# The second layer's experts: slot lists from one-hot matrices, gathered block rows, and weighted results added into the output

### What does this kernel compute?

```python
def _L1_ffn_ref(x, gamma, beta, Wr, br, W1, b1, W2, b2):   # x [3125, 256], E = 8, K = 2, H = 512
    mu = jnp.mean(x, axis=-1, keepdims=True)
    var = jnp.mean(jnp.square(x - mu), axis=-1, keepdims=True)
    xn = (x - mu) * jax.lax.rsqrt(var + EPS) * gamma + beta
    logits = jnp.einsum('bsd,de->bse', xn, Wr) + br
    top_vals, top_idx = jax.lax.top_k(logits, K)
    w = jax.nn.softmax(top_vals, axis=-1)
    w_full = jnp.einsum('bsk,bske->bse', w, jax.nn.one_hot(top_idx, E, dtype=w.dtype))
    y = jnp.zeros(x.shape[:-1] + (DOUT,), x.dtype)
    for e in range(E):
        h = jax.nn.gelu(jnp.einsum('bsd,dh->bsh', xn, W1[e]) + b1[e], approximate=False)
        y_e = jnp.einsum('bsh,hd->bsd', h, W2[e]) + b2[e]
        y = y + y_e * w_full[..., e, None]
    return y
...
    x = x + _L1_gnn_ref(xn, src, dst, edge_type_8, ...) + _L1_mix_ref(xn[None], ...)[0]
    x = x + _L1_ffn_ref(_layernorm(x, axis=-1)[None], ...)[0]
    return x
```

### What was edited?

The slot table in DRAM and its filling are gone. The output array gets 128 more rows, and the host drops them. The normalised nodes go to a DRAM table `xn` group by group, and the nodes themselves go straight to the output; the expert weights are loaded behind both. Each pair's slot is split into a block and a row. One-hot matrices of both, one of them multiplied by the node's number and by the pair's weight, are multiplied on TensorE in 50 accumulating matmuls, which gives for each slot its node and its weight. A block's rows are gathered from `xn` by GpSimd, six blocks ahead. VectorE multiplies a block's result by its slots' weights, and GpSimd adds it into the output by an indirect DMA with an add. Each of these DMAs waits until the one before it has landed, since two blocks can hold the same node. The router's logits go into one PSUM bank, with the bias as a third matmul. The diff, cut to its core:

```diff
@@ constants @@
+AHEAD = 6
@@ relations @@
-            sp.wait_ge(empty_ready, RING_T)
-            for s in range(RING_T):
-                sp.dma_start(K.slots.rearrange("(a s p) d -> p a s d", s=RING_T, p=BLOCK)[:, :, s, :],
-                             empty[:, s:s + 1, :].broadcast_to([BLOCK, SLOT_BLOCKS // RING_T, ROW])).then_inc(K.slots_empty, 16)
...
-            own = K.own_v
-            own.eng = v
-            own.link(nc.vector.memset(empty, 0.0))
-            own.link(nc.vector.tensor_copy(K.nrm[:, 4:5], K.parti[:]))
-            for s in range(RING_T):
-                nc.vector.tensor_scalar(empty[:, s, D:ROW].bitcast(I32), K.nrm[:, 4:5], float(2 * N + s * BLOCK), None, ALU.add).then_inc(empty_ready, 1)
@@ experts1 @@
+    in_block = G[:P, 0:2 * NT * SLOT_BLOCKS].rearrange("p (c j) -> p c j", j=SLOT_BLOCKS)
+    ids_weights = K.X[:P].rearrange("p t d -> p (t d)")[:, 0:2 * NT * 2 * SLOT_BLOCKS].rearrange("p (c a j) -> p c a j", a=2, j=SLOT_BLOCKS)
+    in_row = K.XTraw[:P, 0:2 * NT * BLOCK].rearrange("p (c j) -> p c j", j=BLOCK)
+    rows = K.XTraw[:, 0:TURN * D].rearrange("p (s d) -> p s d", s=TURN)
@@ sync @@
+            for lo, hi in PARTS:
+                sp.dma_start(K.out3[lo:hi], K.X[lo:hi]).then_inc(x_kept, 16)
+            for g in range(NG):
+                sp.wait_ge(xs_ready, g + 1)
+                for lo, hi in PARTS:
+                    sp.dma_start(K.xn3[lo:hi, g * GRP:(g + 1) * GRP, :], bufs[g % 2][lo:hi]).then_inc(xn_out[g % 2], 16)
             for dst, src in big:
                 sp.dma_start(dst, src).then_inc(loaded_big, 16)
-            sp.wait_ge(scattered, scattered_base + 16 * 2 * NT)
-            for u in range(TURN):
-                sp.dma_start(rows[u], block_of(K.slots, u)).then_inc(rows_in[u], 16)
-            with sp.Fori(1, TURNS) as i:
-                for u in range(TURN):
-                    sp.wait_ge(stored[u], i * 16)
-                    sp.dma_start(rows[u], block_of(K.slots, i * TURN + u)).then_inc(rows_in[u], 16)
-            for u in range(TURN):
-                sp.wait_ge(stored[u], 16 * TURNS)
-            for g in range(NG):
-                for k in range(2):
-                    for lo, hi in PARTS:
-                        sp.dma_start(ys_node[lo:hi, k, g * GRP:(g + 1) * GRP, :],
-                                     K.node_ys[k * N:(k + 1) * N, :].rearrange("(p t) d -> p t d", t=NT)[lo:hi, g * GRP:(g + 1) * GRP, :]
-                                     ).then_inc(ys_in[g], 16)
-            for g in range(NG):
-                sp.wait_ge(out_ready, GRP * (g + 1))
-                for lo, hi in PARTS:
-                    sp.dma_start(K.out3[lo:hi, g * GRP:(g + 1) * GRP, :], K.X[lo:hi, g * GRP:(g + 1) * GRP, :]).then_inc(out_stored, 16)
-            sp.wait_ge(out_stored, 16 * NG * len(PARTS))
+            sp.wait_ge(added, 16 * SLOT_BLOCKS)
@@ gpsimd @@
-            pool.wait_ge(rows_kept, NG)
-            pool.wait_ge(K.slots_empty, 16 * RING_T)
-
-            for k in range(2):
-                pool.wait_ge(slots_ready, k + 1)
-                pool.wait_ge(ids_ready, k + 1)
-                for t in range(NT):
-                    nc.gpsimd.indirect_dma_start(K.slots, bass.IndirectOffsetOnAxis(ap=slot_i[:, k, t:t + 1], axis=0),
-                                                 rows_node[:, t, :], None).then_inc(scattered, 16)
-            with pool.Fori(0, TURNS) as i:
-                for u in range(TURN):
-                    hold(pool, K, y_out, i * TURN + u + 1)
-                    nc.gpsimd.indirect_dma_start(K.node_ys, bass.IndirectOffsetOnAxis(ap=rows[u][:, D:ROW].bitcast(I32), axis=0),
-                                                 K.ys[:, u % RING_T, :], None).then_inc(stored[u], 16)
+            for b in range(2):
+                pool.wait_ge(xn_out[b], 16 * len(PARTS) * len(range(b, NG, 2)))
+            pool.wait_ge(x_kept, 16 * len(PARTS))
+            pool.wait_ge(table_ready, 1)
+
+            def gather(j):
+                nc.gpsimd.indirect_dma_start(rows[:, j % TURN, :], None, K.xn, bass.IndirectOffsetOnAxis(ap=from_i[:, j:j + 1], axis=0)
+                                             ).then_inc(rows_in[j % TURN], 16)
+            for j in range(AHEAD):
+                gather(j)
+            for j in range(SLOT_BLOCKS):
+                if j + AHEAD < SLOT_BLOCKS:
+                    if j + AHEAD >= TURN:
+                        pool.wait_ge(rowT_psum, j + AHEAD - TURN + 1)
+                    gather(j + AHEAD)
+                pool.wait_ge(y_out, j + 1)
+                if j > 0:
+                    pool.wait_ge(added, j * 16)
+                nc.gpsimd.indirect_dma_start(K.out, bass.IndirectOffsetOnAxis(ap=to_i[:, j:j + 1], axis=0),
+                                             K.ys[:, j % RING_T, :], None, compute_op=ALU.add).then_inc(added, 16)
@@ tensor @@
+            def logits(t):
+                pe.wait_ge(xt_free, t + 1)
+                lg = PS[:P, 4, t * E8:(t + 1) * E8]
+                for k in range(DK):
+                    nc.tensor.matmul(lg, K.xTs[:, t % GRP, k, :], wr[:, k, :], start=k == 0, stop=False)
+                nc.tensor.matmul(lg, K.ones[0:1, 0:P], br, start=False, stop=True).then_inc(lg_psum, 1)
+            for t in range(NT):
+                if t % GRP == 0:
+                    pe.wait_ge(xs_ready, t // GRP + 1)
+                if t >= 4:
+                    pe.wait_ge(xt_free, t - 3)
+                for k in range(DK):
+                    last_k = nc.tensor.transpose(PS[:, t % 4, k * P:(k + 1) * P], bufs[t // GRP % 2][:P, t % GRP, k * 128:(k + 1) * 128], K.ident[:P, :P])
+                last_k.then_inc(xt_psum, 1)
+                if t >= 2:
+                    logits(t - 2)
+            logits(NT - 2)
+            logits(NT - 1)
...
+            for c in range(2 * NT):
+                if c % NT == 0:
+                    pe.wait_ge(onehots_ready, c // NT + 1)
+                last_c = nc.tensor.matmul(PS[:, 6, 0:2 * SLOT_BLOCKS], in_row[:, c, :], ids_weights[:, c].rearrange("p a j -> p (a j)"),
+                                          start=c == 0, stop=c == 2 * NT - 1)
+            last_c.then_inc(table_psum, 1)
+            pe.wait_ge(experts_ready, 1)
@@ vector @@
-                nc.vector.tensor_copy(slot_i[:, k, :], slotf).then_inc(slots_ready, 1)
-                v.wait_ge(slots_ready, k + 1)
+                link(nc.vector.tensor_copy(slot_i[:, k * NT:(k + 1) * NT], slotf))
+            link(nc.vector.tensor_scalar(blk_i, slot_i, 7, None, ALU.logical_shift_right))
+            link(nc.vector.tensor_scalar(rowin_i, slot_i, BLOCK - 1, None, ALU.bitwise_and))
+            link(nc.vector.tensor_copy(blkf, blk_i))
+            link(nc.vector.tensor_copy(rowinf, rowin_i))
+            v.wait_ge(exp_gives, 1)
+            link(nc.vector.tensor_scalar(m1, ee, 1.0, None, ALU.add))
+            link(nc.vector.reciprocal(w2[:, 0:NT], m1))
+            link(nc.vector.tensor_tensor(w2[:, NT:2 * NT], w2[:, 0:NT], ee, ALU.mult))
+
+            over_blocks = lambda c: c.unsqueeze(2).broadcast_to([P, 2 * NT, SLOT_BLOCKS])
+            link(nc.vector.tensor_tensor(in_block, over_blocks(blkf), rowf[:P, 0:SLOT_BLOCKS].unsqueeze(1).broadcast_to([P, 2 * NT, SLOT_BLOCKS]), ALU.is_equal))
+            v.wait_ge(x_kept, 16 * len(PARTS))
+            link(nc.vector.tensor_tensor(ids_weights[:, :, 0, :], in_block, over_blocks(id2), ALU.mult))
+            link(nc.vector.tensor_tensor(ids_weights[:, :, 1, :], in_block, over_blocks(w2), ALU.mult))
+            for k in range(2):
+                half = slice(k * NT, (k + 1) * NT)
+                nc.vector.tensor_tensor(in_row[:, half, :], rowinf[:, half].unsqueeze(2).broadcast_to([P, NT, BLOCK]),
+                                        rowf[:P].unsqueeze(1).broadcast_to([P, NT, BLOCK]), ALU.is_equal).then_inc(onehots_ready, 1)
...
+            v.wait_ge(table_psum, 1)
+            link(nc.vector.tensor_copy(found, PS[:, 6, 0:SLOT_BLOCKS]))
+            link(nc.vector.tensor_scalar(from_i, found, -1.0, 0.0, ALU.add, ALU.max))
+            link(nc.vector.tensor_scalar(empty, found, 0.0, partf, ALU.is_equal, ALU.mult))
+            link(nc.vector.tensor_scalar(to_f, found, 0.0, float(N + 1), ALU.is_equal, ALU.mult))
+            link(nc.vector.tensor_tensor(to_f, to_f, empty, ALU.add))
+            link(nc.vector.scalar_tensor_tensor(to_i, found, -1.0, to_f, ALU.add, ALU.add))
+            v.sem_inc(table_ready, 1)
+            link(nc.vector.tensor_copy(wslot, PS[:, 6, SLOT_BLOCKS:2 * SLOT_BLOCKS]))
...
-            def result(i, u):
-
-                e = expert_of(i * TURN + u)
-                hold(v, K, y_psum, i * TURN + u + 1)
-                if u >= RING_T:
-                    hold(v, K, stored[u - RING_T], i * 16 + 16)
-                elif not (isinstance(i, int) and i == 0):
-                    hold(v, K, stored[u + RING_T], i * 16)
+            def result(j, u, early):
+
+                e = expert_of(j)
```

(158 more changed lines are left out.)

### Where does the old version spend its time?

How to read it: one execution, slowest core, us unless ns; L and a number is a source line. 1 busy time by engine, 2 the same in 40 slices (tenths; PEclk the granted TensorE clock), 3 DMA queues, 4 the chain that set the end, 5 groups by cost and what they waited for, 6 DMA issues and landing times. The chain is left out here.

```text
span 3120.6 us, 29867 instructions
## 1 busy us (share of the span) xinstructions
PE 1178.1 (38%) x4890; PEld 801.2 (26%) x4891; DVE 1264.1 (41%) x2768; ACT 467.2 (15%) x1463; POOL 1761.6 (56%) x1821
## 2 busy tenths in 40 slices
PE   4570890000554006988982011000008300042994
PEld 3120560000222005973451001000004100042994
DVE  7533433333444355551223343333334433550223
ACT  3230110000111003532221011000001000321441
POOL 3777777777677751000027777777776776325331
PEclk9685555555677557998996555555556555555997
DMA  7666665666566641009456666566665655232225
GB/s 237 209 206 204 212 209 201 213 212 208 174 212 207 202 132 38 0 0 192 145 166 207 202 211 209 201 213 212 210 204 183 209 204 194 58 135 81 70 70 152
DMA packets 182444, 530.92 MB, mean 170 GB/s; under 512 B 70387, under 2 KB 88063, under 8 KB 153293
## 3 DMA queue, kind: packets, MB, share of 16 engines
q1 hardware_dynamic: 90258, 284.94, 26.0%
q0 software_dynamic: 92144, 245.53, 26.0%
HBM read 264.20 MB, written 266.05 MB: 170 GB/s over the span
## 5 line engine op out<-in xcount | busy, mean ns | idle before, releaser
L357 POOL DMA_INDIRECT G<-htab,index_sb x808 | 774.0, 958 | 662.8 <-DMA index_sb<-index 406.3
L357 POOL DMA_INDIRECT G<-btab,index_sb x808 | 773.8, 958 | 270.7 <-issue 244.4
L370 DVE SCALAR_TENSOR_TENSOR G<-G,keep 128x256 f32<-128x256 f32 x808 | 392.3, 486 | 594.3 <-DMA G<-htab,index_sb 548.5
L370 DVE SCALAR_TENSOR_TENSOR G<-G,pen 128x256 f32<-128x256 f32 x808 | 392.2, 485 | 591.8 <-DMA G<-btab,index_sb 546.5
L1183 PE MATMUL PS<-arena,xTs 128*125 128x512 f32 x400 | 178.5, 602 | 14.7 <-ACT arena L1155 14.7
L1336 PE MATMUL PS<-ident,arena 128*128 128x128 f32 x1 | 0.5, 477 | 452.8 <-DVE arena L1371 452.8
L1592 POOL DMA_INDIRECT node_ys<-ys,XT x56 | 68.7, 1226 | 150.3 <-DVE ys L1830 150.3
L612 PE MATMUL PS<-arena 128*128 128x256 f32 x8 | 3.7, 635 | 334.8 <-DVE nrm L667 334.8
L1336 PEld LDWEIGHTS PS<-ident,arena 128*128 128x128 f32 x1 | 0.2, 183 | 453.0 <-DVE arena L1371 453.0
L387 PE MATMUL PS<-ident,G 128*128 128x128 f32 x4 | 1.3, 434 | 298.8 <-DVE G L370 298.8
L1697 PE MATMUL PS<-xTs,G 128*128 128x128 f32 x896 | 110.7, 278 | 0.1
(11 more groups left out here) (355 smaller groups left out, 2225.0 us busy)
## 6 DMA issues: line engine op xcount, KB each, us to landing
hist<-G SPq DMA_DIRECT2D x202, 1024.0 KB
htab<-arena SPq DMA_DIRECT2D x25, 896.0 KB
G<-btab,index_sb POOLq DMA_INDIRECT x808, 2.9
G<-htab,index_sb POOLq DMA_INDIRECT x808, 2.9
arena<-in_ffn_W_dram SPq DMA_DIRECT2D x2, 4096.0 KB
slots<-ys SPq DMA_DIRECT2D x4, 1799.0 KB, 34.8
XT<-slots SPq DMA_DIRECT2D x56, 128.5 KB, 2.1
arena<-node_ys SPq DMA_DIRECT2D x10, 560.0 KB
```

Of the source, the lines that this page charges most:

```text
L357: nc.gpsimd.indirect_dma_start(K.G[:, s, :], None, L.table, bass.IndirectOffsetOnAxis(ap=K.index_sb[:, s:s + 1], axis=0)).then_inc(K.lande ...
L370: nc.vector.scalar_tensor_tensor(K.G[:, s, :], K.G[:, (s - 1) % RING, :], L.factor[:, bass.ds(i * RING + s, 1)], K.G[:, s, :], L.op0, L.op ...
```

### How long did it take before?

| what | before |
|---|---|
| median of 3 runs | 3124.47 us |
| the profiled execution: own time, span | 3122.42 us, 3120.6 us |
| busy: PE, DVE, ACT, POOL | 1178.1, 1264.1, 467.2, 1761.6 us |
| `L1587`, 50 scatters of rows to the slot table (POOL) | 59.0 us, 1180 ns each |
| `L1697` and `L1680`, the experts' matmuls (PE) | 110.7 and 105.8 us |
| `L1592`, 56 scatters of results, from issue to landing | 2.7 us |
| weights of the experts read in `experts1` | about 9.4 MB, at up to 399 GB/s |

### What happened to the run time?

Change in run time: -0.46%.

| what | before | changed |
|---|---|---|
| median time | 3121.88 us (3116.13 to 3127.57, 4 runs) | 3107.88 us (3104.95 to 3112.79, 4 runs) |
| ratio, 95% interval | | 0.9954 (0.9936 to 0.9972) |
| profiled execution: own time, span | 3122.42, 3120.6 us | 3104.95, 3103.1 us |
| start of the `gamma_beta2` load in `experts1` | 2725.37 us | 2724.92 us |
| from there to the first block's matmuls | 144.4 us | 104.3 us |

The four stretches add up to the two spans. The last landing of the changed kernel is the start of its last transfer, 3092.13 us, and the median of 3.8 us to landing. The kernel is 14 us faster by the medians. In the two profiled executions nearly 70 us come off ahead of the loop and behind it, and 52 us are paid in it.

The account below looks back on a forecast made before the run. The prediction took the expert loop to go from TensorE-bound to bound by one serial chain of adds. Gains of 34 + 36 + 10 us minus 57 us gave 23 us less, 3101 us; it predicted 3100 us, between 3045 and 3145.

Parts of the forecast that it names:

- scatters out, one-hot table in: Before the expert loop: about 41 us of new work replaces the 50 row scatters, router 8 us longer; net gain about 34 us.
- result read-back and final pass out: After the loop: everything from the last scatter's landing at 3084.0 to the span's end at 3120.6 goes, 36 us.
- fill of the old slot table out of the relations stage: In `relations`, TensorE is busy only 25 of 40 us while the fill drains; without it about 10 us come back.
- adds in series in the loop: Expert loop: serial adds make a block take about 4.8 us instead of 3.78, so the loop loses 57 us.
- the two graph stages, unchanged code: Ahead of the expert stage: no term in the forecast's sum, so no change of time was counted.
- the addition's read: Expert loop: an adding transfer must also read the output, estimated at 1 us on about 3.8 us for a plain write.
- the passes of VectorE: Before the loop: three passes of 2,800 columns and two of 3,200, about 17 us, the last half overlapping the table.
- The table of 50 one-hot matmuls: Before the loop, on TensorE: 50 matmuls at roughly 0.4 us, clock at 0.50, 20 us.
- The router: Before the loop: a third matmul per tile, 25 of about 0.35 us, adds 8 us.
- The expert weights: Before the loop: 9.4 MB at nearly 400 GB/s, should be in by the time the first block starts.

### Why the prediction held, and where its terms missed

The kernel became 14 us faster, 3107.88 us against 3121.88. The main cause of so small a gain is one serial chain. By the profiled executions the change removed 40 us ahead of the expert loop, 29 us behind it and 16 us in the relations stage. It paid 52 us back in the expert loop, because each block's results are added into the output in DRAM by a transfer that waits for the landing of the one before. Such a transfer starts 0.75 us after that landing and lands in 3.8 us, so a block of 128 slots takes 4.64 us, where TensorE needs 3.73. With plain stores in the place of the adds, still in series, a transfer landed in 2.6 us, a block took 3.72 us, and the kernel 3043.95 us against 3107.88 (51 us of it from the loop). With the adds spread over two output arrays, each ordered only within its array, a block took 3.73 us and the kernel 3057.64 us, though each add took as long as in the changed kernel.

The time was forecast at 3100 us and measured at 3107.88, inside the range of 3045 to 3145. The mechanism, a gain at both ends of the loop against a chain of adds that costs more than TensorE's work, was the forecast one. That the sum came so close is in part luck: three terms came out 16.7 us better than forecast, and two came out 19.7 us worse. By steps, the forecast first:

| step | forecast | the two profiles |
|---|---|---|
| scatters out, one-hot table in | -34 us | -40.1 us |
| result read-back and final pass out | -36 us | -29.4 us |
| fill of the old slot table out of the relations stage | -10 us | -16.0 us between the two graph stages' gathers |
| adds in series in the loop | +57 us | +52.4 us |
| the two graph stages, unchanged code | 0 | +13.1 us |

These sum to -20.0 us; the span fell by 17.5. Of the rest, 2.2 us lie ahead of the first gather, which started at 78.0 us against 75.8.

**The loop** was forecast as issue, landing and a guessed 1 us for the addition's read, 4.8 us a block. The measured block is 4.64 us. The sum came close with parts that were off: between a landing and the start of the next transfer 0.75 us pass, not 1.23 (that was the instruction's busy time, which overlaps the transfer), a plain store lands in 2.6 us by the median, not 2.42, and the addition adds 1.2 us to the landing, not 1. The Trainium skill, "DMA: Bandwidth & Descriptors", section "Anatomy of one DMA — SWDGE (gpsimd) path", says that the roughly 2 us fixed cost is mostly the wait until the last byte is confirmed in the target memory. The plain stores here, with 2.6 us to landing for 128 rows of 1 KB, are in keeping with the size; no run here splits it into its parts. A chain in which each link waits for a landing pays it 56 times.

**Ahead of the loop** the passes of VectorE were priced well: the five large ones are 3.1 and 3.5 us each. The table of 50 one-hot matmuls took 14.4 us, not 20: they were priced at a granted clock of 0.50 (1.2 GHz), and in the 14 us in which they ran without a gap it averaged 0.79: 0.50 up to 2812 us and 1.00, its other level (2.4 GHz), from 2814 us on. The router was 7.6 us longer, against 8 forecast, but not by the price given. The bias matmul is two records of the trace and takes 0.51 us a tile in the chain, 12.8 us for 25 tiles, not 0.35 us; TensorE also started 2.5 us earlier, and gaps of about 0.8 us between groups of five tiles are gone. The expert weights, read behind the other loads and stores, were in SBUF by about 2795 us, well before the first block at 2829 us, so their new place cost nothing.

**Behind the loop** the forecast took off all 36 us after the last landing. But 7 to 8 us between the last landing and the end of the span stand in the changed kernel and in the variant with plain stores alike, so 29 us were to be had.

**The fill** was worth more than forecast. Its four stores stood ahead of the stage's own on the same queue, and the copies to SBUF waited 20 us for the first of these. With the fill put back into the changed kernel the wait was there again, 21 us, and the time 3126.34 us, the level of the kernel before (3126.61 us on that chip).

**The step that failed** is the one that the sum left out: that the stages with unchanged code keep their time. From first to last gather the two graph stages took 2075.8 us together in the changed kernel and 2062.7 us before; the median issue of a gather grew from 946 to 953 ns, and there are 1616 of them. With the 2.2 us ahead of the first gather that took back nearly all that the fill gave, so the expert stage began only 0.5 us earlier. The 13.1 us rest on one profiled execution of each kernel, and a single graph stage differed by 9 us between the kernel before and the same kernel with one unused tile, of the same median time. More executions point the same way: with the fill put back, the last stage, from its first load to the end of the span, was 17.9 us shorter than in the kernel before (377.3 against 395.2 us), yet the median of ten runs was the same as the kernel before's, so some 18 us were lost ahead of it (an estimate from these figures, if that stage is as long in every execution). The new SBUF tile is not the reason (the kernel before with that tile alone: 949 ns, 3126.91 us, ratio 1.0000), nor is it that an adding transfer is in the program (the kernel before with one: 949 ns, ratio 1.0002; the changed kernel with plain stores and one add: 946 ns, 3044.78 us). All three kernels with 56 adds (the changed one, with the fill back, with two output arrays) had 953 to 957 ns and 2073.1 to 2082.1 us, all five others 946 to 949 ns and 2062.7 to 2067.9 us. The adds run after these gathers, so their traffic in the same execution is not the reason either. The cause is open. The same difference gives 8 of the 13 us by which the variant with plain stores beat the 3057 us expected of it.

### What carries over to other kernels?

Before a loop's results are accumulated in memory by transfers, compare the link of that chain, the gap to the next start plus the landing of an adding transfer, with the period of the engine that bounds the loop: here 0.75 + 3.8 us against 3.73 us. If the link is longer, split the destination so that neighbouring transfers need no order between them (summing the two arrays at the end was left out here; what it would take of the 50 us was not measured), and keep the order only where rows can meet. The Trainium skill, "DMA: Bandwidth & Descriptors", section "Rules for kernel authors", says that an accumulating transfer beside another access of the same bytes loses writes unless it waits for the earlier one's semaphore; no run here shows it. And look at what else stands in a queue ahead of a stage's own stores: a table filled "beside" other work cost 12 to 19 us here.

### What did the runs show of the hardware?

- An indirect transfer of 128 rows of 1 KB from SBUF to DRAM landed in 2.6 us (median) as a plain store and in 3.8 us as an add, counted from the start of its instruction. Its instruction on GpSimd took 1130 ns and 1588 ns. After a landing that GpSimd waited for, the next such instruction started 0.75 us later.
- Adds into two arrays in turn, each started about as its neighbour landed (every 3.73 us instead of every 4.64 us), kept their landing of 3.8 us. Whether adds that overlap for longer slow each other was not measured.
- The issue time of identical gathers differed between programs by up to 11 ns (946 to 957 ns), and the two graph stages together by up to 19 us (2062.7 to 2082.1), more than the whole measured change of 14 us. A difference under half a per cent in a kernel like this cannot be read as the worth of the edited stage alone.
